# Three bias additions on GpSimd, moved behind the four value projections of block one

## The chip, the cores and the metric

The kernel runs on all 8 cores of one Trainium2 chip. Each core computes 256 query rows of one of the two batch items, with no exchange between cores. The metric is the device time of the slowest core, in microseconds (us). Before the change it is 343.18 us, the median of 3 runs (343.11 to 358.58).

## The reference

Four residual blocks follow each other on x (2 x 1024 x 512), with a context ctx (2 x 2048 x 512):

```python
x = x + L0_xattn(layernorm(x), ctx)     # one head, width 512
x = x + L0_ffn(layernorm(x))            # low-rank experts with a gate per batch item
x = x + L1_xattn(layernorm(x), ctx, ctx, mask)   # 16 heads of width 32
x = x + L1_ffn(layernorm(x))            # low-rank, gelu

def L0_xattn(x, content):
    queries, keys, values = x @ Wq.T + bq, content @ Wk.T + bk, content @ Wv.T + bv
    attn = softmax(queries @ keys.T / sqrt(512))
    return (x + attn @ values) @ Wo.T + bo
```

The change concerns the last line: `bo` is to be added to the residual x. The kernel adds `bo` to x first and adds the matrix product afterwards, so the bias may be added at any time between the first layer norm (which reads x) and the moment when the product `out0` is to be added.

## The kernel before, in words

A core holds its 256 query rows and 2 extra rows for the gate as three tiles of 128, 128 and 2 rows (`TILES`). A float32 operand is split into a high part of reduced precision (ScalarE copies it) and a low part (VectorE or GpSimd subtracts the high part from the original); TensorE then multiplies high by high, high by low and low by high. The names end in `_high` and `_low`.

One list, `ORDER`, which `block_one_order()` writes out by hand, holds the steps of blocks one and two with the projections of block three between them. Each engine has its own function (`sync`, `gpsimd`, `scalar`, `vector`, `tensor`) that walks the whole list and issues the instructions that it owns in a step. So the list sets the order on each engine, and nothing else does; between engines only semaphores order the work. `increments(step)` says how many instructions a step counts on ScalarE, VectorE and GpSimd, and `counts_after()` derives from it the values that others wait for (`POOL_AT` and its like).

The steps around the change:

- `total`: 15 additions on GpSimd (L508) that sum the exponentials over the 16 key tiles.
- `part n` (n = 0 to 3): ScalarE copies a quarter of the exponentials to `exps_high` (L569), VectorE subtracts to get `exps_low` (L770).
- `split_ctx n`: the same for a quarter of the context, in four instructions each: `ctx_high` (L546, ScalarE) and `ctx_low` (L758, VectorE).
- `attend n`: 48 matmuls (L951) with these four operands. It waits for `part n` and `split_ctx n`. `part 2` and `part 3` wait in turn for `attend 0` and `attend 1`, because two buffers of `exps_high` are used in turns.
- `bias0 t` (t = 0 to 2): the subject of the change. GpSimd adds `bo` to `xs` for one tile (L483), with `xs` and `bo` in SBUF. It waits for the first layer norm and for the load of `bo`.
- `split VALUE_PIECE`: the value weights of block three are split, `w_kv`; GpSimd makes one quarter (L499).
- `sums` (L941, then VectorE's reciprocal L773), `attended c` (VectorE L780, ScalarE L563, GpSimd `oT_low` L487), `split_w` (VectorE L764), `value c` (TensorE L877, VectorE L789, ScalarE L563, GpSimd `rT_low` L487).
- `v n i`: a tile of block three's value projection, 12 matmuls (L917), which needs nothing from block one and fills TensorE's gaps.
- `out0 t`: TensorE (L877) multiplies by Wo, VectorE adds the product from PSUM to `xs` (L794). This instruction waits for `bias0 t`. `moments` (VectorE L617 to L621, GpSimd L457) and `norm` (VectorE L628, GpSimd L478) follow, and `rows_turn` transposes the result on TensorE (L849).

Of the kernel before, what the change touches and what calls it, by code (L numbers as in the profile page):

```python
# [20 lines left out]
QT = OWN // P  # L21
# [3 lines left out]
CT = C // P  # L25
# [30 lines left out]
VALUE_PIECE = len(PIECES)  # L56
# [7 lines left out]
def block_one_order():  # L64
    def k(n, *tiles):
        return [("k", n, i) for i in tiles]

    def v(n, *tiles):
        return [("v", n, i) for i in tiles]

    def each(kind, count, *of):
        return [(kind, *of, i) for i in range(count)]

    def summed(kind, g, count):

        return [step for t in range(count) for step in ((kind, t), ("moments", g, t))] + each("norm", count, g)

    def early(begin, end):
        return [("early", i) for i in range(begin, end)]

    def score(n):
        return [("score", n * CT + i) for i in range(CT)]

    return (
        [("moments", 0, QT)] + each("moments", QT, 0) + [("norm", 0, QT)] + each("norm", QT, 0) + [("rows_turn", 0, c) for c in range(CT)] + [("spread",), ("split_w", 3)] + each("query", CT)
        + [("split", 0), ("folded", 0), ("folded", 1), ("split", 1), ("folded", 2), ("folded", 3), ("query_bias",)]
        + k(0, 0, 1) + [("split", 2), ("small",)] + k(0, 2, 3) + score(0)
        + [("split", 3)] + k(1, 0, 1, 2, 3) + score(1) + [("split", 4)] + k(2, 0, 1) + score(2) + [("split_ctx", 1)] + score(3)
        + [("split_ctx", 0)] + k(2, 2) + [("peak_turn",)] + k(2, 3) + [("peak",), ("exp",), ("total",), ("part", 0)]
        + k(3, 0, 1) + [("part", 1)] + k(3, 2, 3) + [("attend", 0), ("part", 2), ("split_ctx", 2), ("attend", 1)]  # L90
        + [("part", 3), ("split_ctx", 3)] + each("bias0", QT + 1) + [("split", VALUE_PIECE), ("attend", 2), ("sums",), ("split_w", 0), ("attend", 3)]
        + each("attended", CT) + [("split_w", 1)] + v(0, 0) + each("value", CT) + v(0, 1)
        + summed("out0", 1, QT + 1) + v(0, 2, 3) + [("split_w", 2)] + v(1, 0)
        + [("rows_turn", 1, c) for c in range(CT)] + [("logit",), ("down",), ("gate",)] + v(1, 1)
        + [("gate_turn",)] + v(1, 2) + summed("up", 2, QT) + v(1, 3) + v(2, 0)
        + [("rows_turn", 2, c) for c in range(CT)] + each("query1", CT) + v(2, 1)
        + [step for i, (n, tile) in enumerate(EARLY_BESIDE)
           for step in v(n, tile) + early(EARLY_PARTS * i, EARLY_PARTS * (i + 1))]
        + early(EARLY_PARTS * len(EARLY_BESIDE), EARLY) + v(3, 3)
    )  # L100


ORDER = block_one_order()
RING = ("rows_turn", "query", "folded", "query_bias", "k", "v", "score", "peak_turn", "peak", "sums", "value", "out0",
        "logit", "down", "gate_turn", "up", "query1")
# [1516 lines left out]
```

## Time and profile before

| | |
|---|---|
| median of 3 runs | 343.18 us (343.11 to 358.58) |
| the profiled execution, its own time | 343.34 us |
| its span, slowest core (core 3) | 341.6 us |
| spans of the 8 cores | 340.4 to 341.6 us |
| TensorE busy | 326.1 us, 95% |
| VectorE busy | 222.7 us, 65% |
| ScalarE busy | 149.3 us, 44% |
| GpSimd busy | 116.8 us, 34% |

The span runs from the first to the last instruction of a core; the time of the run has 1.7 us more around it. TensorE's busy time is the sum of matmuls whose ends are modelled, so that neighbours overlap a little. In the rows further down PE is TensorE's matmul, PEld its weight load, DVE VectorE, ACT ScalarE, POOL GpSimd and SP the queue that issues the transfers. All times are us from the start of the span of core 3, unless another core is named.

### The profile page before, as it was taken

The numbers are of one execution on the slowest core, as the hardware profiler recorded it, in microseconds if no ns is written. First come the engines' busy times: TensorE is split into PE (matmuls) and PEld (weight loads), VectorE is DVE, ScalarE is ACT, GpSimd is POOL, SyncE is SP. The second block draws the span as 40 slices with busy tenths as digits, with TensorE's granted clock in tenths as the row PEclk, the third lists the DMA queues.
The fourth block names the chain that finished last, engine by engine and source line by source line (L and its number), as shares of the span: only waits on it lengthen the run. The fifth ranks groups of instructions, "written<-read, shape, count | busy, mean of one in ns | idle before, by whom it ended". The sixth has DMA issues, their size and how long they took to land.

```text
span 341.6 us, 6286 instructions; the slowest of 8 cores (340.4 to 341.6 us)
## 1 busy us (share of the span) xinstructions
PE 326.1 (95%) x2373; PEld 256.1 (75%) x2373; DVE 222.7 (65%) x380; ACT 149.3 (44%) x234; POOL 116.8 (34%) x97
## 2 busy tenths in 40 slices
PE   2999999999998999999999999999999999999896
PEld 2888989898898988677888766666666666664795
DVE  5393843788739672634648898888887983885411
ACT  1383414404936361051321134465556565982463
POOL 6030300100792252570300007667657757200400
PEclk9999999999999999999999999999999999999999
DMA  7998998698999089850746118109506960000001
GB/s 166 305 310 295 123 229 260 158 170 206 132 279 244 31 175 223 196 113 0 160 103 146 50 54 187 38 15 231 128 2 149 319 183 0 2 2 0 4 16 48
DMA packets 24046, 46.56 MB, mean 136 GB/s; under 512 B 4778, under 2 KB 7850, under 8 KB 22332
## 3 DMA queue, kind: packets, MB, share of 16 engines
q1 hardware_dynamic: 23724, 46.14, 56.3%
q8 instruction: 20, 0.33, 0.5%
q14 instruction: 10, 0.08, 0.1%
q10 hardware_dynamic: 292, 0.01, 0.1%
HBM read 34.03 MB, written 8.93 MB: 126 GB/s over the span
## 4 chain that ended last, share of the span: by engine, by line
PE 76%; DMA 8%; DVE 7%; ACT 3%; issue 2%; POOL 2%; SPq 1%; DVEq 0%; ACTq 0%; POOLq 0%
PE ps L165 15%; PE ps L917 12%; PE ps L1102 9%; PE ps L1308 8%; PE ps L1296 8%; PE ps L877 7%; PE ps L951 5%; DMA scratch_k<-k_part 5%; PE ps L1315 3%; DMA w_k<-in_wk 3%; DVE part_max L1238 3%; PE ps L1509 2%; PE ps L1503 2%; PE ps L1473 2%; DVE inverse L1213 1%
## 5 line engine op out<-in xcount | busy, mean ns | idle before, releaser
L1159 ACT ACTIVATE exps<-ps 128x1024 f32<-128x1024 f32 x64 | 62.6, 1025 | 40.4 <-PE ps L1296 40.4
L1137 POOL TENSOR_TENSOR pair_sum<-exps,exps 128x1024 f32<-128x1024 f32 x24 | 57.2, 2384 | 65.4 <-ACT exps L1159 65.4
L1238 DVE TENSOR_REDUCE part_max<-ps 128x1 f32<-128x512 f32 x96 | 61.3, 681 | 12.6 <-PE ps L1102 12.2
L1102 PE MATMUL ps<-k_aug,q_aug 114*128 114x512 f32 x128 | 48.3, 430 | 1.8 <-DVE part_max L1238 0.9
L917 PE MATMUL ps<-w_kv,ctxT 128*128 128x512 f32 x192 | 48.5, 396 | 0.0
L165 PE MATMUL ps<-ctxT,w_kv 128*128 128x512 f32 x192 | 45.0, 392 | 0.0
L917 PEld LDWEIGHTS ps<-w_kv,ctxT 128*128 128x128 f32 x192 | 35.8, 188 | 8.5 <-issue 0.5
L1296 PEld LDWEIGHTS ps<-q_aug,k_aug 114*128 114x128 f32 x256 | 36.9, 188 | 6.8 <-issue 2.5
L165 PEld LDWEIGHTS ps<-ctxT,w_kv 128*128 128x128 f32 x192 | 35.6, 188 | 7.3
L1296 PE MATMUL ps<-q_aug,k_aug 114*128 114x256 f32 x256 | 40.2, 286 | 0.0
L1102 PEld LDWEIGHTS ps<-k_aug,q_aug 114*128 114x128 f32 x128 | 23.0, 188 | 16.1 <-DVE part_max L1238 12.0
L1308 PE MATMUL ps<-exps,v_sb 128*32 128x256 f32 x512 | 34.4, 385 | 0.0
L588 ACT ACTIVATE v_sb<-ps 128x512 f32<-128x512 f32 x16 | 9.6, 599 | 48.0 <-PE ps L917 48.0
L585 ACT ACTIVATE k_part<-ps,bk 128x512 fp32r<-128x512 f32 x16 | 10.9, 689 | 32.1 <-PE ps L165 19.2
L165 PE MATMUL ps<-folded,ctxT 128*128 128x258 f32 x192 | 23.9, 283 | 0.2 <-DVE k_part L737 0.2
L165 PEld LDWEIGHTS ps<-folded,ctxT 128*128 128x128 f32 x192 | 23.5, 189 | 0.7 <-DVE k_part L737 0.4
L737 DVE SCALAR_TENSOR_TENSOR k_part<-ps,bk,k_part 128x512 fp32r<-128x512 f32 x16 | 11.8, 740 | 18.7 <-ACT k_part L585 12.3
L785 DVE TENSOR_REDUCE early_max<-ps 128x1 f32<-128x1024 f32 x16 | 19.5, 1224 | 5.2 <-PE ps L1102 5.2
L1308 PEld LDWEIGHTS ps<-exps,v_sb 128*32 128x32 f32 x512 | 13.5, 109 | 12.4 <-issue 4.9
L951 PE MATMUL ps<-exps_high,ctx_high 128*128 128x258 f32 x64 | 18.3, 286 | 1.1 <-DVE ctx_low L758 1.1
L951 PE MATMUL ps<-exps_high,ctx_low 128*128 128x258 f32 x64 | 18.1, 282 | 0.0
L951 PE MATMUL ps<-exps_low,ctx_high 128*128 128x258 f32 x64 | 18.0, 282 | 0.0
(199 smaller groups left out, 491.5 us busy)
## 6 DMA issues: line engine op xcount, KB each, us to landing
k_aug<-scratch_k SPq DMA_DIRECT2D x48, 256.0 KB
scratch_k<-k_part SPq DMA_DIRECT2D x32, 256.0 KB, 8.7
stage<-in_ctxT SPq DMA_DIRECT2D x4, 1024.0 KB, 18.6
stage<-in_ctx SPq DMA_DIRECT2D x4, 1024.0 KB, 11.5
q_aug<-q_part SPq DMA_DIRECT2D x48, 32.0 KB, 1.9
k_aug<-rows SPq DMA_DIRECT2D x10, 128.0 KB
w_q_v<-in_wq0T SPq DMA_DIRECT2D x4, 256.0 KB, 6.7
w_k<-in_wk SPq DMA_DIRECT2D x1, 1024.0 KB, 11.3
```

The lines of the kernel that those rows point to most:

```text
L165: last = nc.tensor.matmul(out, w, x, start=(k == 0), stop=(k == len(pairs) - 1))
L737: v.scalar_tensor_tensor(out=k_part[1][slot % K_SLOTS][:, :], in0=ps[:, bank(step), :], scalar=bk1[:, step[2]:step[2] + 1], in1=k_part[0][ ...
L785: v.tensor_reduce(m.early_max[:, i // 2, i % 2:i % 2 + 1], ps[:, at:at + 2, :].rearrange("p n k -> p (n k)"), AX_X, ALU.max).then_inc(dve_ ...
L877: last = mm(out, w, x, start=(k == 0), stop=(k == len(pairs) - 1))
L917: last = mm(out, w, x, start=(j == 0), stop=(j == len(pairs) - 1))
L951: last = mm(ps[:, c, 0:NT], rows[a][:, k, cols(c)], exps[b][:, k, :], start=(n + k + i == 0), stop=(n == NCH - 1 and k == CT - 1 and i == ...
L1102: return nc.tensor.matmul(out, q_aug[u][:, h, cols(t)], k_aug[(u * HPQ + h) % HEAD_SLOTS][:, n * 512:(n + 1) * 512], start=True, stop=True)
L1137: nc.gpsimd.tensor_tensor(pair_sum[j % 2][:, :, :], probs[2 * j % P_SLOTS][:, :, :], probs[(2 * j + 1) % P_SLOTS][:, :, :], ALU.add).then_ ...
L1159: nc.scalar.activation(probs[g % P_SLOTS][:, :, :].rearrange("p (a b) q -> p a (b q)", a=2), ps[:, at:at + 2, :], ACT.Exp).then_inc(exp_do ...
L1238: v.tensor_reduce(part_max[:, h * QT + t, n:n + 1], ps[:, bank, :], AX_X, ALU.max).then_inc(first_read, 1)
L1296: last = mm(ps[:, SECOND[g % 2] + h // 2, h % 2 * OWN:(h % 2 + 1) * OWN], k_aug[(u * HPQ + h) % HEAD_SLOTS][:, cols(kt)], q_aug[u][:, h, : ...
L1308: last = mm(ps[h * HD:(h + 1) * HD, BOTH, 0:OWN], v_sb[kt // CT][:, kt % CT, (u * HPQ + h) * HD:(u * HPQ + h + 1) * HD], probs[g % P_SLOTS ...
```

## The change

The three `bias0` steps leave their place ahead of the split of the value weights and stand behind the four `value` steps:

```diff
@@ -88,8 +88,8 @@
         + [("split", 3)] + k(1, 0, 1, 2, 3) + score(1) + [("split", 4)] + k(2, 0, 1) + score(2) + [("split_ctx", 1)] + score(3)
         + [("split_ctx", 0)] + k(2, 2) + [("peak_turn",)] + k(2, 3) + [("peak",), ("exp",), ("total",), ("part", 0)]
         + k(3, 0, 1) + [("part", 1)] + k(3, 2, 3) + [("attend", 0), ("part", 2), ("split_ctx", 2), ("attend", 1)]
-        + [("part", 3), ("split_ctx", 3)] + each("bias0", QT + 1) + [("split", VALUE_PIECE), ("attend", 2), ("sums",), ("split_w", 0), ("attend", 3)]
-        + each("attended", CT) + [("split_w", 1)] + v(0, 0) + each("value", CT) + v(0, 1)
+        + [("part", 3), ("split_ctx", 3), ("split", VALUE_PIECE), ("attend", 2), ("sums",), ("split_w", 0), ("attend", 3)]
+        + each("attended", CT) + [("split_w", 1)] + v(0, 0) + each("value", CT) + each("bias0", QT + 1) + v(0, 1)
         + summed("out0", 1, QT + 1) + v(0, 2, 3) + [("split_w", 2)] + v(1, 0)
```

On GpSimd, this is the order of instructions around the two places, with the semaphores that each waits for. A row names the output and the inputs; `w_kv` is the low part of the value weights, `o_all` the running sum of the exponentials, and - and + mark the old and the new place:

```order
 L508 TENSOR_TENSOR o_all<-probsT,o_all 128x258 [waits pool_done,act_done]
 L508 TENSOR_TENSOR o_all<-probsT,o_all 128x258 [waits pool_done] x3
-L483 TENSOR_TENSOR xs<-xs,bo 128x512 [waits bias0_loaded,dve_done] x2
-L483 TENSOR_TENSOR xs<-xs,bo 2x512 [waits bias0_loaded,dve_done]
 L499 TENSOR_TENSOR w_kv_58<-w_q_v,w_kv_57 128x512 [waits act_done]
 L487 TENSOR_TENSOR oT_low<-oT,oT_high 128x258 [waits act_done] x4
 L487 TENSOR_TENSOR rT_low<-rT,rT_high 128x258 [waits act_done] x4
+L483 TENSOR_TENSOR xs<-xs,bo 128x512 [waits bias0_loaded,dve_done] x2
+L483 TENSOR_TENSOR xs<-xs,bo 2x512 [waits bias0_loaded,dve_done]
 L457 TENSOR_TENSOR rstd<-var,power 128x1 [waits dve_done] x2
 L457 TENSOR_TENSOR rstd<-var,power 2x1 [waits dve_done]
```

Three instructions moved past nine others of GpSimd. On the other four queues no instruction changes its place; what they wait for is the same work, under a changed count.

## Rows read from the trace of the kernel before

**Rows 1.** The page: span, busy time and instructions of each engine.
```profile
span 341.6 us, 6286 instructions; the slowest of 8 cores (340.4 to 341.6 us)
PE 326.1 (95%) x2373; PEld 256.1 (75%) x2373; DVE 222.7 (65%) x380; ACT 149.3 (44%) x234; POOL 116.8 (34%) x97
```

**Rows 2.** Chain of waits, 95 to 120 us: start, duration, what.
```profile
94.98 5.52 PE ps L951 x46
...
100.58 1.08 ACT exps_high L569
...
101.68 1.98 DVE exps_low L770
103.67 0.14 DVE ctx_low L758
103.80 1.48 issue
105.28 1.90 DVE ctx_low L758 x3
107.18 0.14 issue
107.31 6.01 PE ps L951 x48
113.32 0.43 PE ps L941 x2
113.75 5.76 PE ps L951 x48
```

**Rows 3.** Timeline, PE around attend 2: start, duration, instruction [idle <-releaser].
```profile
105.93 0.28 PE L951 MATMUL ps<-exps_high,ctx_low 128*128 128x258 f32 x1
107.31 0.36 PE L951 MATMUL ps<-exps_high,ctx_high 128*128 128x258 f32 x1 [1.10 <-DVE ctx_low L758]
107.51 0.28 PE L951 MATMUL ps<-exps_low,ctx_high 128*128 128x258 f32 x1
```

**Rows 4.** Timeline, DVE: part 2 and 3, split_ctx 2 and 3.
```profile
101.68 1.98 DVE L770 TENSOR_TENSOR exps_low<-probsT,exps_high 128x1032 fp32r<-128x1032 f32 x1 [5.34 <-ACT exps_high L569]
103.59 1.77 DVE L758 TENSOR_TENSOR ctx_low<-stage,ctx_high 128x512 fp32r<-128x512 f32 x1
...
103.59 3.58 DVE L758 TENSOR_TENSOR ctx_low<-stage,ctx_high 128x512 fp32r<-128x512 f32 x4
107.40 1.23 DVE L770 TENSOR_TENSOR exps_low<-probsT,exps_high 128x1032 fp32r<-128x1032 f32 x1 [0.24 <-ACT exps_high L569]
108.55 2.49 DVE L758 TENSOR_TENSOR ctx_low<-stage,ctx_high 128x512 fp32r<-128x512 f32 x4
```

**Rows 5.** Timeline, POOL in the same stretch, from windows that cut the group.
```profile
100.03 2.55 POOL L483 TENSOR_TENSOR xs<-xs,bo 128x512 f32<-128x512 f32 x2
102.53 2.28 POOL L483 TENSOR_TENSOR xs<-xs,bo 2x512 f32<-2x512 f32 x1
111.62 2.38 POOL L499 TENSOR_TENSOR w_kv<-w_q_v,w_kv 128x512 fp32r<-128x512 f32 x1 [6.82 <-ACT w_kv L531]
```

**Rows 6.** Timeline, ACT: what feeds DVE's two groups.
```profile
101.56 2.18 ACT L546 ACTIVATE ctx_high<-stage 128x512 fp32r<-128x512 f32 x4
107.28 2.18 ACT L546 ACTIVATE ctx_high<-stage 128x512 fp32r<-128x512 f32 x4
```

**Rows 7.** Timelines, PE of cores 4 and 7: the same matmul.
```profile
107.22 0.36 PE L951 MATMUL ps<-exps_high,ctx_high 128*128 128x258 f32 x1 [1.17 <-DVE ctx_low L758]
...
106.34 0.36 PE L951 MATMUL ps<-exps_high,ctx_high 128*128 128x258 f32 x1 [1.15 <-DVE ctx_low L758]
```

**Rows 8.** Timeline, DVE between attend 2 and the values.
```profile
110.96 1.89 DVE L716 TENSOR_TENSOR w_kv<-w_q_v,w_kv 128x512 fp32r<-128x512 f32 x3
113.79 1.77 DVE L773 RECIPROCAL o_all<-ps 128x258 f32<-128x258 f32 x1 [0.94 <-PE ps L941]
115.48 2.43 DVE L764 TENSOR_TENSOR w_v_low<-stage,w_v_high 128x512 fp32r<-128x512 f32 x4
119.54 1.43 DVE L780 TENSOR_TENSOR oT<-ps,o_all 128x258 f32<-128x258 f32 x4 [1.63 <-PE ps L951]
```

**Rows 9.** Waits of the SP queue, 85 to 200 us: who for whom, total, times, longest.
```profile
SPq L1072 <- PE ps L951: 11.3, 1, 11.3
SPq L1082 <- PE ps L877: 8.0, 1, 8.0
```

**Rows 10.** Stretches: length, then busy us (x) of PE, PEld, DVE, ACT, POOL; PEclk, DMA, GB/s.
```profile
113.00:120.00 7.00, 7.00 (x56) 6.85 (x55) 4.58 (x7) 0.64 (x2) 1.00 (x1) 1.00 0.01 2
130.50:134.10 3.60, 3.60 (x17) 2.95 (x16) 0.00 (x0) 0.60 (x1) 0.00 (x0) 1.00 0.96 199
```

**Rows 11.** Timeline, POOL and then DVE around the new place.
```profile
129.69 0.74 POOL L487 TENSOR_TENSOR rT_low<-rT,rT_high 128x258 fp32r<-128x258 f32 x1 [0.70 <-ACT rT_high L563]
136.27 0.55 POOL L457 TENSOR_TENSOR rstd<-var,power 128x1 f32<-128x1 f32 x1 [5.84 <-DVE var L621]
...
134.14 0.69 DVE L794 TENSOR_TENSOR xs<-ps,xs 128x512 f32<-128x512 f32 x1 [5.05 <-PE ps L877]
136.92 0.69 DVE L794 TENSOR_TENSOR xs<-ps,xs 128x512 f32<-128x512 f32 x1 [0.73 <-PE ps L877]
139.70 0.68 DVE L794 TENSOR_TENSOR xs<-ps,xs 2x512 f32<-2x512 f32 x1 [0.92 <-PE ps L877]
141.44 2.47 DVE L628 TENSOR_SCALAR xn<-xs,mv,rstd 128x512 f32<-128x512 f32 x3
```

**Rows 12.** Chain of waits, 139 to 150 us.
```profile
139.66 8.21 PE ps L917 x36
147.87 1.94 PE ps L849 x12
```

**Rows 13.** Timeline, 163 to 166 us: a GpSimd addition beside VectorE's normalisation.
```profile
163.87 1.27 POOL L478 TENSOR_TENSOR xs<-xs,bo 128x512 f32<-128x512 f32 x1
163.93 1.50 DVE L628 TENSOR_SCALAR xn<-xs,mv,rstd 128x512 f32<-128x512 f32 x1 [0.44 <-POOL rstd L457]
```

**Rows 14.** All instructions of line 628: duration min, median and max in ns.
```profile
L628 DVE TENSOR_SCALAR xn<-xs,mv,rstd x8: 526/538/1500, 5.9 to 163.9; 128x512 f32<-128x512 f32 x6, 2x512 f32<-2x512 f32 x2
```

## The prediction

> **What bounds the kernel now.** I read the page first. TensorE is busy for 326.1 of 341.6 us [rows 1], so a change is worth only what it gives TensorE. GpSimd, the engine of the moved work, is busy a third of the time, and its own load decides nothing. Then I followed the chain of waits around the old place [rows 2]. It leaves TensorE at 100.50, where attend 0 ends, because attend 1 has its operands already. The chain's side branch is the one that attend 2 waits for: ScalarE's exps_high, VectorE's exps_low, four ctx_low, and TensorE again at 107.31. So attend 1 does not last as long as the preparation of attend 2, and TensorE stands still in between: it starts a matmul at 105.93 and the next at 107.31 [rows 3].
>
> The timeline of VectorE tells why the preparation is long [rows 4]. The same two groups of instructions, of the same shapes, occur twice. In the first occurrence exps_low takes 1.98 us and the four ctx_low 3.58, the first of them 1.77 alone. In the second occurrence they take 1.23 and 2.49. ScalarE writes ctx_high beside both, with 2.18 us each time [rows 6], so ScalarE is not the difference. The difference is GpSimd: beside the first occurrence the three additions of bo run from 100.03 to 104.81 [rows 5], beside the second it is idle until 111.62. The ends fit each other. The second addition ends at about 102.55, and exps_low ends 1.1 us later, about one undisturbed duration. The third addition, on 2 rows, takes 2.28 us where one on 128 rows takes about 1.3, as if it began at 103.6 when exps_low ended. The first ctx_low ends at 105.36, 0.55 us after that addition. They take turns.
>
> Here a rule can be held against the rows. The Trainium skill, "SBUF — State Buffer", section "Who interferes with whom", says that VectorE and GpSimd share one pair of ports under an exclusive lock, and that a VectorE instruction with two SBUF inputs is shut out for the whole of a GpSimd instruction that reads SBUF. By that rule the delay is all of a piece and goes away completely with the additions; a reading as shared bandwidth would leave the time of both engines partly as it is. The order of ends above agrees with the lock.
>
> **The change, part by part.**
>
> *Removed at the old place.* From the start of exps_low to the end of ctx_low VectorE needs 103.59 + 3.58 - 101.68 = 5.49 us now. The undisturbed pair needs 108.55 + 2.49 - 107.40 = 3.64 us [rows 4]. Without the additions ctx_low would end at 101.68 + 3.64 = 105.32, and with the 0.14 us that its signal takes [rows 2] TensorE could go on at 105.46. The four ctx_high end at 103.74 [rows 6], early enough for the four ctx_low, of which the last would start at about 104.7. TensorE's own work lasts longer: matmuls of attend follow each other every 0.12 us, so the next would start at 106.05 [rows 3]. Of the 1.85 us that VectorE wins, TensorE can use only what it waits. Between the starts at 105.93 and 107.51 lie 1.58 us where two steps of 0.12 would do, which is 1.34 us; the idle time that the row itself states is 1.10 us, since it counts from the modelled end of the last matmul. I take **1.3 us**, nearer the first, because starts are recorded and ends modelled. The two values are the bounds of this term. The wait that ends there falls away wholly, with 0.6 us to spare. Other cores show the same wait, 1.17 us on core 4 and 1.15 on core 7 [rows 7], so the slowest core wins what the others win.
>
> *What is late next.* Attend 2 would last from 106.05 to 112.1, the sums 0.4 us more, and attend 3 could begin at 112.5. Its operands don't move, since exps_high of part 3 waits for attend 1, whose end stays. VectorE has them at 111.04 [rows 4], 1.4 us early. VectorE's reciprocal is held by w_kv until 112.85 and so wins 0.94 instead of 1.3 us; it then ends at 114.6 and w_v_low at 117.0, and the first oT is wanted at 119.54 - 1.3 = 118.2 [rows 8]. There are 1.2 us left. The transfers that come after are released by TensorE's own events: the loads of the heads wait for attend 3 and those of the query rows for out0 [rows 9], and the DMA engines are all but idle from 113 to 120 us [rows 10], so they start 1.3 us earlier with no backlog in front. From attend 3 on everything shifts by the same 1.3 us.
>
> *The removed wait on GpSimd.* Behind the additions stood w_kv, which waits for ScalarE until 111.62, 6.82 us after the last addition [rows 5]. It gains nothing and loses nothing.
>
> *Added at the new place.* GpSimd issues rT_low for the last time at 129.69 and ends at 130.43 [rows 11]; in the new kernel that is 129.1. TensorE and ScalarE wait for nothing that stands behind. The additions then take 2 x 1.3 us and a third one; undisturbed it takes about 1.2 us (104.81 less 103.6), at worst 2.28 [rows 5]. So tile 0 is ready at 130.4, tile 1 at 131.7 and tile 2 between 132.9 and 134.0. VectorE wants them 1.3 us earlier than now: at 132.8, 135.6 and 138.4 [rows 11]. The slack is 2.4, 3.9 and at least 4.4 us. Neither VectorE nor GpSimd has an instruction between 130.5 and 134.1 [rows 10], and that stretch is 1.3 us earlier in the new kernel. GpSimd's next instruction, rstd, is wanted at 135.0, a microsecond or more after the last addition. Cost: zero.
>
> The third addition can meet VectorE's first addition of out0, from 132.8 on. Such a meeting has a price in this trace: L628 takes 1.50 us where its median is 0.54, beside a GpSimd addition [rows 13, 14], so 0.96 us. It would fall on VectorE, not on TensorE: the chain goes through v projections of 8.21 us after out0 [rows 12], and the last xn is ready at 143.91 where TensorE wants it at 147.7, so 3.8 us cover it. If that cover were gone, the price would be 0.96 us. By the same section of the Trainium skill's "SBUF — State Buffer" this particular meeting is free, as the VectorE instruction reads PSUM and only one tensor from SBUF; no row before shows that pair, and the sum is the same by both.
>
> *Sum.* The profiled execution took 343.34 us, with 1.7 us around its span. 343.34 - 1.3 = 342.0, and the span would be 340.3. The median of the runs is 0.16 us below the profiled one, so the forecast for it is 343.18 - 1.3 = **341.9 us**, 0.4% less.
>
> **The rivals.**
>
> *The wait moves and the gain is spent later.* Attend 3 or oT would wait for VectorE, or a transfer whose time is fixed would end last. For it speaks that the margins are 1.4 and 1.2 us, not large. Against it speaks that they are counted in undisturbed rows. It gives 343.2 us if all is spent, 342.5 if about half is. Chance 0.10.
>
> *Only a part of VectorE's delay is GpSimd's.* If exps_low's 0.75 us were of another cause and only 1.09 us of ctx_low went, ctx_low would end at 106.1, TensorE would go on at 106.2 and win about 1.15; if only exps_low's part went, about 0.75. This gives 342.0 to 342.4 us. Against it stands the undisturbed pair beside the same work of ScalarE. Chance 0.07.
>
> *The additions come too late at the new place.* This is the slower side. The place is the chain from out0 over the layer norm to the transposes at 147.87 [rows 12]. It decides only once the last addition ends after 138.4 + 3.8 = 142.2, that is when the three take over 13.1 us from 129.1, and the kernel is slower than before from 14.4 us on, three times the 4.78 us that they take now. With three times the worst row for each, 3 x 6.84 = 20.5 us, they would end at 149.6, the loss is 7.4 - 1.3 = 6.1 us, and the time 349.3 us. Only a GpSimd shut out by VectorE again and again could do it, and VectorE has nothing to run there [rows 10]. Chance 0.02.
>
> *The change does nothing.* If TensorE's wait had another end than ctx_low, the time would be 343.2 us. The releaser in [rows 3] and the same pattern on every core speak against it. Chance 0.04.
>
> **How the numbers follow.** The forecast keeps 0.77. Its own range is 341.8 to 342.1 us by the bounds of 1.34 and 1.10; the scatter between undisturbed executions (343.11 to 343.34) adds about 0.2 us on each side. Below, the gain can't exceed the 1.85 us of VectorE by any step shown, which gives 341.3, less a little scatter 341.2. Above, the range takes in the rivals up to no change, 343.2. I give 341.2 to 343.2. A change of 2% would be 6.9 us, about what a measurement of this kernel can tell from none. No case with a gain reaches it, and the late additions reach it only in a still worse form than the one priced. So: faster by over 2% 0.01, within 2% 0.98, slower by over 2% 0.01.
>
> **What the profile of the changed kernel would show.** exps_low of part 2 at about 1.25 us and its four ctx_low at about 2.5; no idle time of TensorE ahead of attend 2; attend 3 starting about 1.3 us earlier with no wait before it; the three additions starting near 129 us, about 1.3 us each, the third too; xs of out0 waiting for TensorE, not for GpSimd; a span of about 340.3. The prediction is wrong if exps_low or the first ctx_low stays long without the additions beside it, if a new wait appears ahead of attend 3, oT or the transposes, or if the shift is there at 150 us and gone at the end.

## The result, and the profile after

The changed kernel takes 342.0 us (median of 7 runs, 341.68 to 342.45), the kernel before 343.23 us beside it. The ratio is 0.9971, with a 95% interval of 0.9959 to 0.9983: 1.2 us faster, where 1.3 were forecast. The span of the slowest core is 340.2 us, where 340.3 were forecast.

The chain of waits after, on its slowest core (core 1; start, duration, what), is the answer to [rows 2]:

```profile
94.97 17.00 PE ps L951 x142
111.97 0.43 PE ps L941 x2
112.41 5.76 PE ps L951 x48
118.17 0.02 issue
118.19 0.44 DVE oT L780
```

The side branch over ScalarE and VectorE is gone. Three quarters of attend follow each other as one piece of 142 matmuls, and attend 3 starts at 112.41 where it started at 113.75. The side branch itself, from VectorE's timeline (start, duration, instruction, idle time before it and what ended it), answers [rows 4]:

```profile
101.67 1.23 DVE L770 TENSOR_TENSOR exps_low<-probsT,exps_high 128x1032 fp32r<-128x1032 f32 x1 [5.36 <-ACT exps_high L569]
102.82 2.50 DVE L758 TENSOR_TENSOR ctx_low<-stage,ctx_high 128x512 fp32r<-128x512 f32 x4
107.39 1.23 DVE L770 TENSOR_TENSOR exps_low<-probsT,exps_high 128x1032 fp32r<-128x1032 f32 x1 [2.08 <-ACT exps_high L569]
108.55 2.49 DVE L758 TENSOR_TENSOR ctx_low<-stage,ctx_high 128x512 fp32r<-128x512 f32 x4
```

The first occurrence now looks like the second: 1.23 and 2.50 us, where there were 1.98 and 3.58. Between them VectorE is idle for 2.08 us, where it was for 0.24. That is the 1.85 us which VectorE won, and TensorE used 1.34 of them. At the new place, GpSimd and then VectorE in the timeline of the same core answer [rows 11]:

```profile
128.35 0.74 POOL L487 TENSOR_TENSOR rT_low<-rT,rT_high 128x258 fp32r<-128x258 f32 x1 [0.70 <-ACT rT_high L563]
129.06 3.78 POOL L483 TENSOR_TENSOR xs<-xs,bo 128x512 f32<-128x512 f32 x3
134.95 0.55 POOL L457 TENSOR_TENSOR rstd<-var,power 128x1 f32<-128x1 f32 x1 [2.11 <-DVE var L621]
...
132.80 0.69 DVE L794 TENSOR_TENSOR xs<-ps,xs 128x512 f32<-128x512 f32 x1 [5.04 <-PE ps L877]
```

The three additions take 3.78 us where they took 4.78, and end at 132.84. VectorE's addition of out0 waits for TensorE, not for them.

One number resolves more than the times do. The cores reach exps_low of part 2 at times that differ by a microsecond or more, before and after alike (100.66 to 101.73 and 100.33 to 101.67 us), and this scatter moves the slowest core. So I take, on each core, its span less the start of that exps_low, and call it the **tail**. On core 3 before it is 341.6 - 101.68 = 239.92 us, on core 1 after 340.2 - 101.67 = 238.53. The mean over the 8 cores is 239.83 before (239.72 to 239.92) and 238.46 after (238.39 to 238.53). These are tails of one profiled execution each; by them the change is worth 1.37 us, and to every core about the same.

In the last four comparisons below the kernels, the one before too (360.70 us), ran at a lower granted clock, 0.81 from about 20 to 180 us in the profiled executions, so those four can't be set beside the others by time.

### The profile page after: what moved, and what is told of

Its sections match the earlier page's. It is cut to its first block, busy times and chain, and to the rows that moved or that the text cites. A ratio compares the mean times of both kernels' runs of the same rounds, so it can differ in the third digit from the quotient of the medians.

```text
span 340.2 us, 6286 instructions; the slowest of 8 cores (338.8 to 340.2 us)
## 1 busy us (share of the span) xinstructions
PE 325.6 (96%) x2373; PEld 256.0 (75%) x2373; DVE 221.3 (65%) x380; ACT 149.1 (44%) x234; POOL 115.2 (34%) x97
## 4 chain that ended last, share of the span: by engine, by line
PE 88%; DVE 5%; POOL 2%; issue 1%; DMA 1%; ACT 1%; SPq 0%; DVEq 0%; POOLq 0%
PE ps L165 21%; PE ps L917 12%; PE ps L1102 9%; PE ps L1308 8%; PE ps L1296 8%; PE ps L877 7%; PE ps L951 7%; PE ps L1315 3%; DVE part_max L1238 3%; PE ps L894 3%; PE ps L1509 2%; PE ps L1503 2%; PE ps L1473 2%; PE ps L849 1%; DMA xs<-in_x 1%
## 5 line engine op out<-in xcount | busy, mean ns | idle before, releaser
L165 PE MATMUL ps<-ctxT,w_kv 128*128 128x512 f32 x192 | 45.0, 391 | 0.0
L165 PEld LDWEIGHTS ps<-ctxT,w_kv 128*128 128x128 f32 x192 | 35.6, 188 | 7.3
L165 PEld LDWEIGHTS ps<-folded,ctxT 128*128 128x128 f32 x192 | 23.4, 189 | 0.2
L165 PE MATMUL ps<-folded,ctxT 128*128 128x258 f32 x192 | 23.5, 282 | 0.0
```

The source lines that it names most:

```text
L165: last = nc.tensor.matmul(out, w, x, start=(k == 0), stop=(k == len(pairs) - 1))
```

## The experiments

There are two theories of why the wait went. By the first, a GpSimd addition and a VectorE subtraction with two SBUF inputs take turns, the new place is free, and only the meetings count. By its rivals they share bandwidth, or the place in the order or the traffic at 100 us matters, or the new place has a hidden price. The tail tells them apart where the times can't.

| kernel | median time, us (runs) | ratio to before, 95% interval | tail, us |
|---|---|---|---|
| changed | 342.0 (7) | 0.9971 (0.9959 to 0.9983) | 238.46 |
| changed, again | 342.44 (6) | 0.9968 (0.9956 to 0.9980) | 238.48 |
| no additions | 342.26 (12) | 0.9967 (0.9953 to 0.9980) | 238.46 |
| only the first stays | 342.0 (5) | 0.9961 (0.9947 to 0.9975) | 238.50 |
| only the third moves | 342.65 (10) | 0.9971 (0.9961 to 0.9980) | 238.78 |
| additions wait for ctx_low | 343.26 (10) | 1.0003 (0.9993 to 1.0014) | 240.13 |
| memsets at the old place | 341.77 (7) | 0.9963 (0.9951 to 0.9975) | 238.48 |
| six more additions | 341.95 (6) | 0.9958 (0.9944 to 0.9972) | 238.47 |
| twelve more additions | 347.39 (1) | | 244.09 |

**The change again.** No edit.

> The changed kernel again, as the control for its neighbours on the same chip. Theory T (turns): a GpSimd addition that reads SBUF and a VectorE instruction with two SBUF inputs run one after the other; without the additions beside them exps_low takes 1.23 us and the four ctx_low 2.5, TensorE does not wait ahead of attend 2, and the kernel is 1.3 us faster than before (ratio 0.996). Rival R (scatter between executions only): ratio 1.000.

It came as the first theory expects: ratio 0.9968, exps_low 1.23 us and ctx_low 2.49, a tail of 238.48. This is the control of the next three.

**No additions at all.** Against the changed kernel; block one's output then lacks its bias.

```diff
-        + each("attended", CT) + [("split_w", 1)] + v(0, 0) + each("value", CT) + each("bias0", QT + 1) + v(0, 1)
+        + each("attended", CT) + [("split_w", 1)] + v(0, 0) + each("value", CT)  + v(0, 1)
...
-                dve.wait_ge(pool_done, POOL_AT[("bias0", t) if kind == "out0" else ("norm", 1, t)])
+                dve.wait_ge(pool_done, POOL_AT[("value", CT - 1) if kind == "out0" else ("norm", 1, t)])
```

> The three additions of bo are left out (so block one's output lacks its bias); nothing takes their place. Theory T with a free new place: the time of the changed kernel within 0.2 us, TensorE's matmul of attend 3 and its transposes after out0 at the same distance from attend 1. Rival N (the new place costs something that the trace hides): this kernel is faster than the changed one by 0.5 us or more, and xs of out0 comes earlier than in the changed kernel.

The tail is 238.46 us, to the hundredth that of the changed kernel, and the ratio 0.9967. So the new place costs nothing, and the change takes from the additions all that they could give.

**Only the third addition moves.** This edit and the next are shown against the kernel before.

```diff
-        + [("part", 3), ("split_ctx", 3)] + each("bias0", QT + 1) + [("split", VALUE_PIECE), ("attend", 2), ("sums",), ("split_w", 0), ("attend", 3)]
-        + each("attended", CT) + [("split_w", 1)] + v(0, 0) + each("value", CT) + v(0, 1)
+        + [("part", 3), ("split_ctx", 3)] + each("bias0", QT) + [("split", VALUE_PIECE), ("attend", 2), ("sums",), ("split_w", 0), ("attend", 3)]
+        + each("attended", CT) + [("split_w", 1)] + v(0, 0) + each("value", CT) + [("bias0", QT)] + v(0, 1)
```

> Only the third addition (2 rows) moves; the first two stay. Theory T: the second addition ends at about 102.55 on a core where exps_low begins at 101.68, so exps_low still takes 1.98 us, but the first ctx_low falls from 1.77 to 0.69; ctx_low ends at 106.1, TensorE waits about 0.15 us ahead of attend 2 and the kernel wins 1.1 to 1.2 of the 1.34 us. Rival S (shared bandwidth, the slowdown in proportion to the work that lies beside): exps_low below 1.98 and the two additions longer than 1.3 us.

The timeline of core 2, VectorE, GpSimd and then TensorE at the start of attend 2:

```profile
102.27 2.03 DVE L770 TENSOR_TENSOR exps_low<-probsT,exps_high 128x1032 fp32r<-128x1032 f32 x1 [5.36 <-ACT exps_high L569]
104.23 2.49 DVE L758 TENSOR_TENSOR ctx_low<-stage,ctx_high 128x512 fp32r<-128x512 f32 x4
...
100.67 2.54 POOL L483 TENSOR_TENSOR xs<-xs,bo 128x512 f32<-128x512 f32 x2
...
106.52 0.28 PE L951 MATMUL ps<-exps_high,ctx_low 128*128 128x258 f32 x1
106.86 0.36 PE L951 MATMUL ps<-exps_high,ctx_high 128*128 128x258 f32 x1
107.05 0.29 PE L951 MATMUL ps<-exps_low,ctx_high 128*128 128x258 f32 x1
```

The second addition keeps its usual 1.27 us and holds exps_low at 2.03; ctx_low is undisturbed at 2.49. The two delays belong to two separate meetings, and one of them can be taken away alone. Shared bandwidth would have lengthened the additions too. TensorE has 107.05 - 106.52 - 0.24 = 0.29 us of delay left, where about 0.15 was expected; 0.07 of the difference is the restart, which takes 0.19 instead of 0.12. The tail says 239.83 - 238.78 = 1.05 us of gain, a little under the 1.1 to 1.2 expected.

**Only the first addition stays.**

```diff
-        + [("part", 3), ("split_ctx", 3)] + each("bias0", QT + 1) + [("split", VALUE_PIECE), ("attend", 2), ("sums",), ("split_w", 0), ("attend", 3)]
-        + each("attended", CT) + [("split_w", 1)] + v(0, 0) + each("value", CT) + v(0, 1)
+        + [("part", 3), ("split_ctx", 3)] + [("bias0", 0)] + [("split", VALUE_PIECE), ("attend", 2), ("sums",), ("split_w", 0), ("attend", 3)]
+        + each("attended", CT) + [("split_w", 1)] + v(0, 0) + each("value", CT) + [("bias0", 1), ("bias0", 2)] + v(0, 1)
```

> The first addition stays at the old place, the other two move. Theory T: it runs from 100.0 to 101.3 and is over 0.4 us before exps_low begins, so there is nothing to take turns with: exps_low 1.23, ctx_low 2.5, no wait of TensorE, the time of the changed kernel within 0.2 us. Rival P (it is the place in GpSimd's order, or the traffic at 100 us, not the meeting): a wait of TensorE ahead of attend 2 stays, 0.4 us or so, a third of what it was.

The timeline of core 7, VectorE and GpSimd:

```profile
101.67 1.23 DVE L770 TENSOR_TENSOR exps_low<-probsT,exps_high 128x1032 fp32r<-128x1032 f32 x1 [5.36 <-ACT exps_high L569]
...
100.05 1.29 POOL L483 TENSOR_TENSOR xs<-xs,bo 128x512 f32<-128x512 f32 x1
```

The addition ends 0.33 us before exps_low begins, and nothing is held. The tail is 238.50. The old place by itself costs nothing, and neither does an addition there; what costs is an addition that still runs when VectorE starts.

**The additions stay, but wait for ctx_low of quarter 2.** Against the kernel before.

```diff
-                pool.wait_ge(dve_done, DVE_AT[("norm", 0, t)])
+                pool.wait_ge(dve_done, DVE_AT[("split_ctx", 2)])
```

> The order of the kernel before, but each addition waits until the four ctx_low of the quarter 2 are done (about 105.3). They then run from 105.4, beside part 3. Theory T: TensorE's wait ahead of attend 2 is gone as in the changed kernel; exps_low of part 3 begins at 107.4 in the second addition and ends at about 109.1 instead of 108.6; the third addition shuts out the first ctx_low until 110.3, so ctx_low ends at 112.6 and TensorE, which wants it at 112.4, waits 0.2 to 0.4 us ahead of attend 3. So 0.9 to 1.1 us faster than before. Rival M (a margin of 1.4 us covers one meeting): no wait of TensorE, 1.3 us faster than before.

The wait ahead of attend 2 went, and one of 1.34 us came ahead of attend 3, where 0.2 to 0.4 were expected. The whole gain is lost (ratio 1.0003), and by the tail the kernel is 0.3 us slower than before. The timeline of core 4, VectorE, GpSimd, and TensorE at attend 3:

```profile
106.97 1.63 DVE L770 TENSOR_TENSOR exps_low<-probsT,exps_high 128x1032 fp32r<-128x1032 f32 x1 [2.08 <-ACT exps_high L569]
108.52 4.65 DVE L758 TENSOR_TENSOR ctx_low<-stage,ctx_high 128x512 fp32r<-128x512 f32 x4
108.52 1.77 DVE L758 TENSOR_TENSOR ctx_low<-stage,ctx_high 128x512 fp32r<-128x512 f32 x1
111.42 1.75 DVE L758 TENSOR_TENSOR ctx_low<-stage,ctx_high 128x512 fp32r<-128x512 f32 x1
...
107.47 2.27 POOL L483 TENSOR_TENSOR xs<-xs,bo 2x512 f32<-2x512 f32 x1
111.18 1.44 POOL L499 TENSOR_TENSOR w_kv<-w_q_v,w_kv 128x512 fp32r<-128x512 f32 x1 [1.44 <-ACT w_kv L531]
...
113.32 0.36 PE L951 MATMUL ps<-exps_high,ctx_high 128*128 128x258 f32 x1 [1.34 <-DVE ctx_low L758]
```

The first two meetings are the expected ones: exps_low is held to 1.63 us, and the first ctx_low to 1.77 by the third addition, which ended at 109.74. They make ctx_low late enough for a third meeting that I had not counted. The fourth ctx_low starts at 111.42, 0.24 us after GpSimd's w_kv, which ends at 112.62; it is held too and takes 1.75. In the kernel before, ctx_low was done at 111.04, ahead of w_kv at 111.62 [rows 4, 5]. A delay of 1.5 us made a further one of 1.1. The turns go the other way round as well: beside VectorE's three instructions on w_kv, which end at 112.85, GpSimd's takes 2.38 us in the kernel before [rows 5, 8], and 1.44 here. The margin of 1.4 us that the prediction read ahead of attend 3 is right only as long as this second partner is not met.

**Memsets instead of additions at the old place.** Nine memsets, beside the changed kernel's additions at the new place, into memory that nothing reads. In the code of this and the following kernels a step `junk` issues one such instruction.

```diff
-        + [("part", 3), ("split_ctx", 3), ("split", VALUE_PIECE), ("attend", 2), ("sums",), ("split_w", 0), ("attend", 3)]
+        + [("part", 3), ("split_ctx", 3)] + each("junk", 9) + [("split", VALUE_PIECE), ("attend", 2), ("sums",), ("split_w", 0), ("attend", 3)]
...
+            elif step[0] == "junk":
+                pool.wait_ge(pool_done, POOL_AT[step] - 1)
+                pool.wait_ge(bias0_loaded, 16)
+                nc.gpsimd.memset(junk, 1.0).then_inc(pool_done, 1)
```

> The changed kernel with nine memsets of 128x504 on GpSimd at the old place (about 0.52 us each, from 100 to 104.8), into memory that nothing reads. They write SBUF and read nothing. Theory T in the form of the skill's rule (only an instruction that reads SBUF shuts out one with two SBUF inputs): exps_low 1.23 and ctx_low 2.5, the time of the changed kernel. Rival W (every GpSimd instruction that touches SBUF takes its turn): exps_low up to 0.5 us longer and each ctx_low up to 0.5 us longer, a wait of TensorE of 1 us or more.

The timeline of core 1, VectorE and GpSimd (line 775 is 770 of the other kernels, 763 is 758):

```profile
102.45 1.23 DVE L775 TENSOR_TENSOR exps_low<-probsT,exps_high 128x1032 fp32r<-128x1032 f32 x1 [5.36 <-ACT exps_high L574]
103.60 2.49 DVE L763 TENSOR_TENSOR ctx_low<-stage,ctx_high 128x512 fp32r<-128x512 f32 x4
...
100.95 5.14 POOL L488 MEMSET o_all<- 128x504 f32 x9
```

The memsets run from 100.95 to 106.09, right through exps_low and all four ctx_low, and hold none of them. GpSimd's writing is not what VectorE waits for. This is what the Trainium skill says in "SBUF — State Buffer", section "Who interferes with whom": two SBUF inputs contend with a GpSimd instruction that reads SBUF, not with one that only writes it. Here the trace agrees, 1.23 and 2.49 us.

**Six and twelve more additions at the new place.**

```diff
-        + each("attended", CT) + [("split_w", 1)] + v(0, 0) + each("value", CT) + each("bias0", QT + 1) + v(0, 1)
+        + each("attended", CT) + [("split_w", 1)] + v(0, 0) + each("value", CT) + each("bias0", QT + 1) + each("junk", 6) + v(0, 1)
...
+                nc.gpsimd.tensor_tensor(junk, bo0[:, 0:504], bo0[:, 0:504], ALU.add).then_inc(pool_done, 1)
```

> The changed kernel with six more additions of 128x504 on GpSimd behind the three of bo, into memory that nothing reads; they end at about 132.8 + 7.6 = 140.4, and rstd of the first tile waits for them instead of running at 135. Theory T with the margin of 3.8 us ahead of the transposes: xn is ready at about 143.5, TensorE wants it at 146.5, so the time is that of the changed kernel. Beside them VectorE adds out0 (PSUM and one SBUF input) and computes statistics (one SBUF input): 0.69 us each if only two SBUF inputs take turns. Rival V (any VectorE instruction takes turns with a GpSimd addition): these at 1.2 us or more.

The timeline of core 1, GpSimd and VectorE (line numbers are 1 to 5 higher than in the other kernels):

```profile
129.10 3.78 POOL L484 TENSOR_TENSOR xs<-xs,bo 128x512 f32<-128x512 f32 x3
132.96 6.55 POOL L488 TENSOR_TENSOR o_all<-bo 128x504 f32<-128x504 f32 x6
...
132.84 0.69 DVE L799 TENSOR_TENSOR xs<-ps,xs 128x512 f32<-128x512 f32 x1 [5.04 <-PE ps L882]
133.57 0.69 DVE L622 BATCH_NORM_STATS2 stats<-xs 128x6 f32<-128x512 f32 x1
...
140.15 2.93 DVE L633 TENSOR_SCALAR xn<-xs,mv,rstd 128x512 f32<-128x512 f32 x3
```

GpSimd is busy without a break until 139.5, and the tail stays at 238.47. Beside its additions, VectorE's out0 addition with one SBUF input and its statistics take 0.69 us as ever. An addition of `bo0` to itself takes 1.03 us here and not the 1.26 that I had read from two different inputs, so the six took 6.55 us where 7.6 were planned.

> As the run before with twelve more additions: they end at about 132.8 + 15.2 = 148.0, rstd follows, and the last xn is ready at about 150.3. By the margin of 3.8 us TensorE, which wants the first xn at 146.5, waits about 2.5 to 4 us ahead of the transposes, and the kernel takes that much more than the changed one (344.5 to 346 us). If the margin were larger than read from the chain, the loss is under 1 us.

This was one execution, 347.39 us, and its tail is 244.09 (243.69 to 244.26 over the cores), so 5.6 us longer than that of the changed kernel, where 2.5 to 4 were expected. The timeline of core 2 shows the waits, TensorE, VectorE and then GpSimd:

```profile
147.01 0.30 PE L854 MATMUL ps<-ident,xn 128*128 128x128 f32 x1 [0.81 <-DVE xn L633]
148.88 2.88 PE L854 MATMUL ps<-ident,xn 128*128 128x128 f32 x11 [1.56 <-DVE xn L633]
...
146.32 0.55 DVE L633 TENSOR_SCALAR xn<-xs,mv,rstd 128x512 f32<-128x512 f32 x1 [6.46 <-POOL rstd L458]
146.94 1.88 DVE L633 TENSOR_SCALAR xn<-xs,mv,rstd 128x512 f32<-128x512 f32 x1
...
145.73 1.57 POOL L458 TENSOR_TENSOR rstd<-var,power 128x1 f32<-128x1 f32 x3
147.28 1.25 POOL L479 TENSOR_TENSOR xs<-xs,xn 128x512 f32<-128x512 f32 x1
```

The stretches of the same core give length, busy us (x) of PE, PEld, DVE, ACT and POOL, then the granted clock, DMA share and GB/s:

```profile
140.00:146.00 6.00, 6.00 (x28) 4.81 (x26) 0.00 (x0) 3.07 (x6) 5.61 (x7) 1.00 0.79 145
150.00:152.00 2.00, 1.99 (x13) 1.17 (x13) 0.63 (x2) 0.39 (x1) 2.00 (x3) 0.50 0.02 8
154.00:156.00 2.00, 2.00 (x7) 1.55 (x6) 1.97 (x3) 0.00 (x0) 2.00 (x3) 0.50 0.00 0
158.00:160.00 2.00, 2.00 (x10) 1.41 (x9) 0.81 (x4) 0.60 (x1) 0.00 (x0) 1.00 0.00 0
```

The waits themselves are 0.81 + 1.56 = 2.4 us. The first is the lateness of xn: the first tile came at 146.87, and the moment to start was 146.2 on this core. The second is a further meeting: the second tile of xn takes 1.88 us and not 0.55, beside GpSimd's last rstd and its next addition, and comes at 148.82. The rest is the clock. TensorE had run at full speed to 146; after the two pauses the granted clock is 0.50 (1.2 GHz) from about 150 to 157, and the transposes that take 2.09 us in the changed kernel take until 151.76. The eight matmuls behind them (L165) take 3.78 us where they take 1.99 in the run with six, and the matmuls of the gate (L986, at 159.12) start 57.76 us after exps_low where they start 52.08 after it in the run with six. The whole loss is there by then, and TensorE has no wait in between that the run with six does not have. So what lies beyond the cover costs over twice the wait. These two runs only bracket how deep the cover is: 10.4 us of GpSimd's work are inside it, 17.0 are not.

**Four runs whose times decide nothing.** They ran beside a kernel before of 360.70 us (see the result), so only their timelines are read here, and no time or tail of theirs stands in the table. The first of them moves a value tile, against the changed kernel:

```diff
-        + each("attended", CT) + [("split_w", 1)] + v(0, 0) + each("value", CT) + each("bias0", QT + 1) + v(0, 1)
-        + summed("out0", 1, QT + 1) + v(0, 2, 3) + [("split_w", 2)] + v(1, 0)
+        + each("attended", CT) + [("split_w", 1)] + v(0, 0, 2) + each("value", CT) + each("bias0", QT + 1) + v(0, 1)
+        + summed("out0", 1, QT + 1) + v(0, 3) + [("split_w", 2)] + v(1, 0)
```

> The changed kernel with one value tile of block three, v 0 2, taken from behind out0 and put behind v 0 0, so that TensorE has 2.74 us more work while GpSimd makes oT_low beside VectorE's w_o_low. Theory T: TensorE's wait of 0.28 us for oT_low goes away; the transposes lose 2.74 of the 3.9 us that xn is early, and still don't wait. So 0.3 us less than the changed kernel, about ratio 0.995 against the kernel before. Rival Q (the margin ahead of the transposes is gone, or the later load of wq1 ends last): a wait of TensorE at the transposes, no gain.

Ratio 0.9998 (0.9989 to 1.0007). TensorE has no wait for oT_low here, but it has none either in the kernels without the edit that ran beside it. The run is inconclusive, and whether the edit wins 0.3 us at full clock stays open.

> Ten more additions at the new place instead of twelve; with 1.1 us each the first xn is ready at about 144.7 and the last at 147.1, where TensorE begins the transposes at 146.5. Theory L (beyond the margin each us costs one, and the clock stays if the pauses are short): a wait of 0.3 to 0.6 us, clock 1.00 throughout, 0.3 to 0.6 us slower than the changed kernel. Rival K (any pause there drops the granted clock): a stretch at 0.5 and a loss of 2 us or more.

> Eleven more additions: first xn at about 145.8, last at 148.2. Theory L with a pause of about 1.5 us: a loss of 1.5 us if the clock stays at 1.00. Rival K: the run with twelve had pauses of 0.81 and 1.56 us, a granted clock of 0.50 from 150 to about 157 us and a loss of 5.4 us; if the same happens here, the loss is 3.5 to 4.5 us, out of proportion to the one addition less.

With ten and with eleven more additions, by the edit of the six (360.64 us, and ratio 0.9995), the transposes have no wait at this clock, at which the matmuls in front of them last longer. They neither confirm nor deny what a pause between the lengths of the two runs above costs.

> The changed kernel with five multiplications by 1.0 of 128x504 on GpSimd (tensor_scalar, one SBUF input) at the old place. Theory T in the form of the skill's rule (a GpSimd instruction that reads SBUF takes turns with one that has two SBUF inputs): exps_low and the first ctx_low are each held by up to one such instruction, and TensorE waits ahead of attend 2 again, as long as they run into 102 us and beyond. Rival I (it takes two SBUF inputs on both sides): exps_low 1.23, ctx_low 2.5, the time of the changed kernel.

The edit is that of the memsets, with five times `nc.gpsimd.tensor_scalar(junk, bo0[:, 0:504], 1.0, None, ALU.mult)`. The time (ratio 0.9999) decides nothing, but the timeline does, as VectorE's own durations are the same at this clock. Core 5, GpSimd in windows that show single instructions, then VectorE:

```profile
112.33 1.47 POOL L488 TENSOR_SCALAR o_all<-bo 128x504 f32<-128x504 f32 x1
113.89 1.89 POOL L488 TENSOR_SCALAR o_all<-bo 128x504 f32<-128x504 f32 x1
...
113.21 1.23 DVE L775 TENSOR_TENSOR exps_low<-probsT,exps_high 128x1032 fp32r<-128x1032 f32 x1 [6.02 <-ACT exps_high L574]
114.36 1.09 DVE L763 TENSOR_TENSOR ctx_low<-stage,ctx_high 128x512 fp32r<-128x512 f32 x1
115.38 0.68 DVE L763 TENSOR_TENSOR ctx_low<-stage,ctx_high 128x512 fp32r<-128x512 f32 x1
```

exps_low starts in the last 0.6 us of a multiplication and is not held; the next multiplication starts beside it and takes 0.4 us more; the first ctx_low starts beside that one and takes 0.4 us more, not the 1.4 us that the multiplication still lasts. The same happens once more: the third ctx_low starts at 115.98 beside the last multiplication and takes 1.08, and on all 8 cores the four ctx_low take 3.30 or 3.31 us together, 0.8 more than undisturbed. So a GpSimd instruction with one SBUF input does delay VectorE, but only by a part of its length. Both theories named in advance are wrong on this point, and why it is 0.4 us stays open.

## Why the prediction was right, point by point

- *What TensorE waits for.* Right. Without the additions exps_low takes 1.23 us and ctx_low 2.5, and with them the wait is gone. The run in which only the third moves, and the one in which the first stays, show that the meetings do it.
- *The size.* 1.34 us between starts and 1.10 us of stated idle time were the bounds, 1.3 the value. The tail gives 1.37, just above the upper bound: a gap read between recorded starts was the better measure. The median of the runs moved by 1.2, with an uncertainty of 0.4.
- *The new place is free.* Right, and shown by the kernel without any additions (238.46 us of tail in both). The third addition ended at 132.84, just ahead of the 132.9 to 134.0 given for it.
- *What is late next.* Attend 3 came at 112.41 (forecast 112.5) without a wait, the reciprocal ended at 114.5 (114.6), w_v_low at 116.9 (117.0), oT was wanted at 118.19 (118.2). That the margin of 1.4 us ahead of attend 3 would be no more than its number says was wrong in one respect: the run with the additions in between shows that VectorE, once late by 1.5 us, meets GpSimd's w_kv and becomes late by 2.6.
- *The meeting of the third addition with out0.* It was a sliver here, 132.80 against 132.84, and the run with six more additions shows it free. The same run shows the statistics free as well. The three xn are not: pushed together with GpSimd's additions on xn (L479 there), they take 2.93 instead of 2.47 us, the kind of meeting that [rows 13] had priced at 0.96.
- *The slower rival.* Its point of decision, 13.1 us, is borne out only as lying between two runs: 10.4 us of GpSimd's work at the new place cost nothing, 17.0 us cost 5.6. Its price was mis-sized in two ways. For 17.0 us its counting gives 17.0 - 13.1 = 3.9 us of wait, and TensorE's stated waits were 2.4; even the last tile of xn came only 3.1 us after the moment to start (149.27 against 146.2). And it counted each us of wait as one, where the clock makes it more, 5.6 us for 2.4.

## What to carry to other kernels

When a VectorE instruction with two SBUF inputs is longer in one place than in another with the same shape, look at what GpSimd does beside it. Move GpSimd's additions to where VectorE is idle or works from PSUM; where that can't be had, it is enough that the addition ends before VectorE starts. A margin read from a trace holds only as far as the late instruction meets nothing new, and a wait that TensorE does take can cost its clock as well.

## What the runs showed of the hardware that was not expected

- GpSimd instructions differ in what they hold. Additions of two SBUF inputs hold VectorE for all of their remaining length (exps_low 2.03 instead of 1.23 us, ctx_low 1.77 instead of 0.68). A multiplication with one SBUF input of 1.47 us holds it for 0.4 us. A memset of 0.57 us holds nothing. The Trainium skill, "SBUF — State Buffer", section "Who interferes with whom", calls the shared ports an exclusive lock, held for the whole instruction in its sentence on VectorE's two-port modes, and excepts a GpSimd instruction that only writes. The additions behave like that lock, and the memsets like the exception; for the multiplication the measured 0.4 us stands against a lock for the whole instruction.
- The granted clock fell to 0.50 for about 7 us after waits of 0.81 and 1.56 us that followed each other with a single matmul between them, in the run with twelve more additions. After the single wait of 1.34 us in the run with the waiting additions the granted clock stayed at 1.00 (111 to 140 us), and its tail is 0.3 us over that of the kernel before, whose own wait was 1.10.
